# Group statistics of a two-stage convolution kernel: the sum over a group moved from the tensor engine to small transfers through memory

### What is the reference?

```python
def _gn(v, G=32, eps=1e-5):          # each group: 8 channels of one image
    g = v.reshape(B_, G, C_ // G, H_, W_)
    m = jnp.mean(g, axis=(2, 3, 4), keepdims=True)
    s = jnp.var(g, axis=(2, 3, 4), keepdims=True)
    return ((g - m) / jnp.sqrt(s + eps)).reshape(v.shape)

rep = _silu(_bn(_conv(x, w3, 1), g1, b1, m1, v1) + _bn(_conv(x, w1, 0), g2, b2, m2, v2))
y = rep + _conv(x, dw7, 3, groups=DIM) + _conv(x, dwk, K // 2, groups=DIM)   # two depthwise 7x7
_silu(_bn(y, g3, b3, m3, v3))

x = x + _L0_conv_ref(_gn(x), ...)
```

### Which lines change?

The first three chunks are as before. From chunk 3 on, each partition's three numbers (1, mean, variance) are stored to memory by Pool, ahead of the last strip that it normalises; after that strip Pool loads them back, so that every partition gets the 24 numbers of its group's 8 channels. DVE forms the group's mean and variance from them with one aggregation, at channel 1 of the next step, and the scale at channel 2; before, the scale was formed at channel 7 of the step before. Pool's normalising of a chunk starts by so much later. The two matmuls, and the DVE steps between them, are gone for 29 chunks. Small waits of the weight sums are changed to match. In the dense stage PE waits for the two halves of the input channels one at a time for the first tile. In the last tile the residual of the tile before it is added ahead of the last pair of products, and ACT's first activation works on whole planes of the tile.

```diff
+ON_ARRAY = 3
...
+    one = sb(ctx, "channel", [P, 3])
+    mv = one[:, 1:3]
+    group = sb(ctx, "group", [P, CC, 3])
+    gm = sb(ctx, "gm", [P, 2])
...
+        def store_stats(n):
+            pool.wait_ge(q_aggr, n + n - ON_ARRAY + 1)
+            pool.dma_start(bn_d[n], one[:]).then_inc(pieces_stored, 16)
+        def load_stats(n):
+            pool.wait_ge(pieces_stored, 16 * (n - ON_ARRAY + 1))
+            wait(pool, q_var, n)
+            src = bass.AP(bn_d.tensor, bn_d[n].offset, [[CC * 3, B], [0, CC], [1, CC * 3]])
+            pool.dma_start(group[:].rearrange("p c v -> p (c v)"), src).then_inc(group_loaded, 16)
         def normalise(n, s, q):
...
             for k in POOL_STRIPS if n == 0 else range(STRIPS):
+                if n >= ON_ARRAY - 1 and n < CHUNKS - 1 and k == STRIPS - 1:
+                    store_stats(n + 1)
                 dst, src = strip(s, q, k)
...
             if has(n, CHUNKS - 3):
                 normalise(n + 2, s, (q + 2) % X_SLOTS)
+            if has(n, CHUNKS - 4):
+                load_stats(n + 3)
...
-            pe.wait_ge(q_var, n + 3)
+            if j == 0:
+                pe.wait_ge(w_step, 1)
+            else:
+                pe.wait_ge(w_abs, j)
...
-                if has(n, CHUNKS - 4):
-                    if c == CC - 2:
-                        group_mean(n + 3)
-                    if c == CC - 1:
-                        group_var(n + 3)
...
+                if ON_ARRAY - 2 <= n <= CHUNKS - 3 and c == 2:
+                    group_std(n + 2)
                 take_conv(n, m, s, c)
...
-                if has(n, CHUNKS - 4) and c == CC - 1:
-                    group_std(n + 3)
...
+        def group_stats(n, s):
+            dve.wait_ge(group_loaded, 16 * (n - ON_ARRAY + 1))
+            nc.vector.bn_aggr(gm[:], group[:].rearrange("p c v -> p (c v)")).then_inc(q_aggr, 1)
+            dve.wait_ge(q_aggr, n + n - ON_ARRAY + 2)
+            wait(dve, st_stored[s], n // 2 * 16)
+            wait(dve, xp_ready, (n - 1) * STRIPS)
+            nc.vector.tensor_scalar(neg[s][:], gm[:, 0:1], -1.0, None, ALU.mult)
+            nc.vector.tensor_scalar(var[:], gm[:, 1:2], GN_EPS, 1.0 / (XS * XS), ALU.add, ALU.mult).then_inc(q_var, 1)
...
-                if has(n, CHUNKS - 4) and c == 5:
-                    stat_deviation(n + 3, m + 1 + s, 1 - s)
...
                 if has(n, CHUNKS - 4) and c == PIECES - EARLY:
                     stat_pieces_done(n + 3)
+                    wait(dve, pieces_stored, 16 * (n + 2 - ON_ARRAY + 1))
+                    stat_aggregate(1 - s)
                 if has(n, CHUNKS - 2) and c < BLOCKS:
                     take_low(n + 1, 1 - s, c)
                 if has(n, CHUNKS - 4):
                     if c < PIECES - EARLY:
                         stat_piece(r + (q + 3) // 4, (q + 3) % 4, EARLY + c)
-                    if c == PIECES - EARLY:
-                        stat_aggregate(1 - s)
-                    if c == CC - 1:
-                        stat_variance(n + 3)
+                if ON_ARRAY - 2 <= n <= CHUNKS - 3:
+                    if c == 1:
+                        group_stats(n + 2, s)
+                    if c == 2:
+                        stat_scale(n + 2, s)
...
-                if has(n, CHUNKS - 4) and c == CC - 1:
-                    stat_scale(n + 3, 1 - s)
...
-                            for ci in range(CT):
-                                pe.wait_ge(u_low[ci], i // 2)
+                            pe.wait_ge(u_low[0], i // 2)
...
+                            if ci == 1 and start and c == 0 and i in (2, 4):
+                                pe.wait_ge(u_low[1], i // 2)
...
+        def silu_plane(j):
+            src = strided(y[1], j * N3, (W, QUADS), (1, 2), (2, HALF_W))
+            dst = strided(rep[1], j * W, (4 * W, QUADS), (HALF_W, 2), (1, HALF_W))
+            return nc.scalar.activation(dst, src, ACT.Silu, bias=bias1[:, 1:2], scale=scale1[:, 1:2])
...
         def last_silu(i):
-            act.wait_ge(last_rows, i)
-            silu_rows(1, LAST_ROWS[i][0], LAST_ROWS[i][-1] + 1).then_inc(last_first, 1)
+            wait(act, last_rows, i)
+            for j in LAST_ROWS[i]:
+                done = silu_plane(j)
+            done.then_inc(last_first, 1)
...
+                    end = not prepare and c == 1
+                    if before and end:
+                        add_residual(*before)
                     pair(b, h, c, 2)
                     rows(b, h, c)
-                    if before:
+                    if before and not end:
```

More of the change, by code:

```diff
@@ L115, in build @@
     dw_d = nc.dram_tensor("depthwise_out", [C, CELLS, B, CELL], F32, kind="Internal").ap()
+    bn_d = nc.dram_tensor("channel_stats", [CHUNKS, P, 3], F32, kind="Internal").ap()
     st_d = nc.dram_tensor("gn_stats", [B, C, 2], F32, kind="Internal").ap()
@@ L154, in build @@
         first = depthwise(nc, root, sb, sem, bank, pair, mem, weights, consts, dw7, dwk, xc, x3, vec_d, sc_d, dw_d,
-                          st_d)
+                          bn_d, st_d)
         second = dense(nc, root, sb, sem, bank, banks, mem, x3, dw_d, st_d, out3)
@@ L237, in wait, with depthwise @@
         eng.wait_ge(sem, value)
-def depthwise(nc, ctx, sb, sem, bank, pair, mem, weights, consts, dw7, dwk, xc, x3, vec_d, sc_d, dw_d, st_d):
+def depthwise(nc, ctx, sb, sem, bank, pair, mem, weights, consts, dw7, dwk, xc, x3, vec_d, sc_d, dw_d, bn_d,
+              st_d):
     T, A, GS = pair, [bank[0], bank[1], bank[6]], bank[7]
@@ L292, in depthwise @@
     bn = [sb(ctx, f"bn{s}", [P, PIECES, 6]) for s in range(2)]
-    mv = sb(ctx, "mv", [P, 2])
+    one = sb(ctx, "channel", [P, 3])
+    mv = one[:, 1:3]
+    group = sb(ctx, "group", [P, CC, 3])
+    gm = sb(ctx, "gm", [P, 2])
     dev = sb(ctx, "dev", [P, 2])
@@ L320, in depthwise @@
     st_stored = [sem(f"st_stored{s}") for s in range(2)]
+    pieces_stored, group_loaded = sem("pieces_stored"), sem("group_stats_loaded")
     q_pieces, q_aggr, q_gmean = sem("bn_pieces"), sem("bn_aggr"), sem("group_mean")
@@ L382, in gpsimd @@
         nc.gpsimd.memset(ones, 1.0).then_inc(w_ones, 1)
+        nc.gpsimd.memset(one[:, 0:1], 1.0).then_inc(w_ones, 1)
         nc.gpsimd.memset(ones16, 1.0).then_inc(w_ones, 1)
@@ L587, in weight_sum @@
             taps = 3 if j < 6 else CT
-            pe.wait_ge(w_ones, 2)
+            pe.wait_ge(w_ones, 3)
             pe.wait_ge(w_mag, j + 1)
-            pe.wait_ge(q_var, n + 3)
+            if j == 0:
+                pe.wait_ge(w_step, 1)
+            else:
+                pe.wait_ge(w_abs, j)
             for co in range(CT):
@@ L600, in weight_rows @@
             pe.wait_ge(w_diag, 2 * CT)
-            pe.wait_ge(q_var, n + 3)
+            if i == 0:
+                pe.wait_ge(w_abs, W_PARTS)
+            else:
+                pe.wait_ge(w_row, i)
             for co in range(CT):
@@ L630, in step @@
                 if is_step(n, 3) and c == 1:
-                    pe.wait_ge(q_var, 6)
+                    pe.wait_ge(q_var, ON_ARRAY)
                     pe.wait_ge(bn_loaded, 16 * 12)
@@ L1396, in scalar @@
         act.wait_ge(y_part[1], 4 * B)
-        silu_rows(1, 1, 3).then_inc(last_first, 1)
+        last_silu(0)
         last_silu(1)
```

### What does the profiler show before the change?

How to read it: one execution, slowest core, us unless ns; L and a number is a source line. 1 busy time by engine, 2 the same in 40 slices (tenths; PEclk the granted TensorE clock), 3 DMA queues, 4 the chain that set the end, 5 groups by cost and what they waited for, 6 DMA issues and landing times.

```text
span 1661.9 us, 31393 instructions
## 1 busy us (share of the span) xinstructions
PE 1613.5 (97%) x13233; PEld 1125.9 (68%) x13233; DVE 1507.9 (91%) x2006; ACT 958.7 (58%) x1151; POOL 182.3 (11%) x186
## 2 busy tenths in 40 slices
PE   4999999999998999999999999999999999999997
PEld 4999899999984555555555555555555555555554
DVE  7888788899999999999999999999999999999984
ACT  3677677777775555555455455455455455555543
POOL 2433333335330000000000000000000000000000
PEclk9999999999999999999999999999999999999999
DMA  9899999999884554554554454455454455454443
GB/s 242 281 313 317 268 270 291 282 300 297 225 250 150 191 213 166 186 186 157 176 211 182 175 197 158 169 204 196 162 206 162 156 202 210 157 195 177 157 148 124
DMA packets 130448, 345.06 MB, mean 208 GB/s; under 512 B 22762, under 2 KB 89218, under 8 KB 130306
## 3 DMA queue, kind: packets, MB, share of 16 engines
q1 hardware_dynamic: 130306, 343.04, 62.2%
HBM read 239.97 MB, written 103.04 MB: 206 GB/s over the span
## 4 chain that ended last, share of the span: by engine, by line
PE 89%; DVE 5%; DMA 2%; issue 2%; ACT 2%; POOL 0%; DVEq 0%; POOLq 0%
PE banks L1283 67%; PE banks L574 13%; PE banks L552 9%; DMA depthwise_out<-high 2%; DVE high L825 1%; ACT high L664 1%; DVE low L976 0%; PE banks L534 0%; PE banks L529 0%; DVE bn L780 0%; ACT high L673 0%; DVE high L1482 0%; ACT high L1347 0%; DVE high L1441 0%; DVE high L1518 0%
## 5 line engine op out<-in xcount | busy, mean ns | idle before, releaser
L1283 PE MATMUL banks<-high,low 128*128 128x392 f16 x6912 | 1149.4, 328 | 8.1 <-DVE high L1482 5.1
L1283 PEld LDWEIGHTS banks<-high,low 128*128 128x128 f16 x6912 | 669.1, 97 | 488.1 <-issue 6.1
L1347 ACT ACTIVATE high<-high,bias,scale 128x784 f32<-128x784 f32 (+2 forms) x132 | 138.0, 1094 | 390.4 <-DVE high L1528 384.1
L574 PE MATMUL banks<-high 120*128 120x168 f16 (+3 forms) x4608 | 305.4, 219 | 6.1 <-issue 3.1
L574 PEld LDWEIGHTS banks<-high 120*128 120x128 f16 (+1 forms) x4608 | 299.3, 97 | 10.1 <-issue 3.6
L825 DVE TENSOR_TENSOR high<-banks,high 120x1024 f16<-120x1024 f32 x192 | 234.1, 1220 | 32.2 <-ACT high L664 31.5
L664 ACT CAST high<-banks 120x1024 f16<-120x1024 f32 x192 | 194.1, 1011 | 99.2 <-PE banks L552 99.0
L552 PE MATMUL banks<-turn,mid 128*120 128x128 f32 (+1 forms) x1536 | 208.3, 279 | 9.9 <-DVE high L825 6.2
L1307 ACT CAST high<-high 128x1680 f16<-128x1680 f32 x124 | 154.0, 1242 | 96.6 <-DVE high L1469 81.6
L1482 DVE TENSOR_TENSOR high<-high 128x1680 f16<-128x1680 f32 x124 | 181.5, 1463 | 0.0
L552 PEld LDWEIGHTS banks<-turn,mid 128*120 128x120 f32 (+1 forms) x1536 | 164.8, 136 | 12.2 <-DVE high L825 7.7
(11 more groups left out here) (124 smaller groups left out, 834.8 us busy)
## 6 DMA issues: line engine op xcount, KB each, us to landing
low<-in_x_chunks SPq DMA_DIRECT2D x64, 784.0 KB, 15.9
depthwise_out<-high SPq DMA_DIRECT2D x32, 1568.0 KB, 14.5
high<-depthwise_out SPq DMA_DIRECT2D x64, 784.0 KB, 7.2
high<-in_x SPq DMA_DIRECT2D x64, 784.0 KB, 8.8
out<-high SPq DMA_DIRECT2D x63, 784.0 KB, 3.9
high<-band_vectors SPq DMA_DIRECT2D x64, 450.0 KB, 9.0
low<-in_x SPq DMA_DIRECT2D x16, 1624.0 KB, 7.8
mid<-in_x SPq DMA_DIRECT2D x16, 1624.0 KB, 7.8
```

The source lines that it names most:

```text
L574: last = nc.tensor.matmul(dst, D[s][0:size, zd, c, v, :], band[:, r0:r0 + y1 - y0, 0:SW], start=(v == 0 and j == 0), stop=(v == BLOCKS - 1 ...
L1283: last = nc.tensor.matmul(acc, wt[k][:, zw, ci, dx, c * P:(c + 1) * P], U[h][:, zx, ci, PLACE[k], :, 2 * dx:2 * dx + W], start=(n == 0), s ...
L1347: done = nc.scalar.activation(dst, src, ACT.Silu, bias=bias1[:, c:c + 1], scale=scale1[:, c:c + 1])
```

### How long did it take before?

| what | value |
|---|---|
| median time | 1659.78 us (1656.86 to 1666.26) |
| the profiled execution | 1663.75 us, its span 1661.9 us, granted clock 0.995 |
| PE busy | 1613.5 us, 97% of the span |
| DVE busy | 1507.9 us, 91% |
| ACT busy | 958.7 us, 58% |
| POOL busy | 182.3 us, 11%, all in the first 12 of 40 slices |
| matmuls of the depthwise stage (line 574) | 305.4 us |
| turns of the depthwise stage (line 552) | 208.3 us |
| matmuls of the dense stage (line 1283) | 1149.4 us |

### What was predicted before the run?

The prediction took PE to bound the depthwise stage. Matmuls (7.5 us) and last tile (1.2 us) gave 1659.8 - 8.7, or about 1651 us, range 1643 to 1669.

### Faster or slower?

The kernel now needs 6.2% more time.

The changed kernel takes 1762.91 us, the median of 4 runs (1762.64 to 1763.40), beside 1658.32 us for the kernel before; the ratio is 1.0621, with a 95% interval of 1.0597 to 1.0646. It is slower by 104.6 us by the medians. The two profiled executions are 98.9 us apart (spans of 1760.8 and 1661.9 us), since the profiled one of the kernel before took 1663.75 us, 5.4 over this median. In them the whole slowdown lies in the depthwise stage: PE's first matmul of the dense stage starts at 596.76 us, and at 496.82 us before, 99.9 us later. From there to the end the changed kernel takes 1164.0 us (1760.8 - 596.76), where it took 1165.1 us.

The account below looks back on a forecast made before the run.

Parts of the forecast that it names:

- What bounds the stage: Depthwise stage: PE is busy for all of a 50 us stretch, so what leaves its stream should leave the time.
- The price of a matmul: Depthwise stage, 29 chunks: each one-column matmul removed saves 0.13 us, 58 of them 7.5 us.
- The round trip: Each depthwise step: store and load on Pool's own queue take 2 to 3.5 us each, with some 7 us available.
- The rival in the prediction: Depthwise stage: numbers or Pool's last strip about 0.7 us late in 29 steps, about 1671 us; chance of slower 0.21.
- The late scale: Depthwise steps: scale comes near channel 2, Pool's 4.97 us of strips end close to the next turns; no price given.
- The last tile: Dense stage's end: residual's 1.78 us leave DVE's stretch before the last products; 1.2 us counted, first activation included.
- the split wait: Dense stage's start: PE's wait for the two halves of the input channels split; counted as nothing.

### Why was the prediction wrong?

The main cause of the slowdown is that DVE and behind it PE wait in every step for the three numbers' way through memory. With the transfers taken out, constants in place of the group's numbers and all else of the change left, the kernel took 1664.23 us, beside 1664.75 us for the kernel before in the same runs; with the transfers kept but their numbers unread, 1673.77 us; with the numbers read, 1762.91 us against 1658.32 for the kernel before in those runs. The wait is worth 89 us by the difference of the two medians, 96 us if each is taken beside the kernel before of its own runs.

- **What bounds the stage.** The prediction said PE, since PE was busy for all of a stretch of 50 us. That held for the kernel before: with the two one-column matmuls of each step left out and nothing else, it took 7.1 us less (1653.45 beside 1660.54 us, interval 3 to 11). It no longer held after: a loop of latencies sets the step, 17.76 us by its own parts where PE's work had set 14.18.
- **The price of a matmul.** The forecast of 0.13 us each, 7.5 us in all, was right for the kernel before: 7.1 us by the medians, and 0.29 us less for the pair in undisturbed steps.
- **The round trip, the step that failed.** The prediction expected the store and the load to land in "2 to 3.5 us each", and counted some 7 us from the store to the moment DVE wants the numbers. That count was near: with the numbers unread, 7.7 us passed. The landing times were mis-sized: the store took 3.9 us and the load 6.9 us. From the store's issue to DVE's aggregation 10.9 us passed (4.04 + 6.84), near 4 us more than the 7 allowed. So the added work was not in time, and a round took 17.76 us, 3.58 us longer than the 14.18 us of an undisturbed step before. Over the same 28 steps of the profiled executions, with the disturbed steps of before counted, the stage grew by 89.5 us, and by 99.9 us in all. The estimate had no row behind it: the one row of a small transfer, 15.1 us, was set aside because it stood in SyncE's queue behind large ones, and a separate queue was taken for a free one. It isn't free of the traffic. With the large transfers held until the load had landed, the load fell to 4.6 us, and the store, now beside them, rose to 6.9. The transfer engines had a busy share of 0.99 before: the prediction quotes that number and draws nothing from it. Traffic is not all of the miss either: the lowest medians of any run, 3.9 and 4.6 us, are both over 3.5.
  The Trainium skill, on the page "DMA: Bandwidth & Descriptors", section "Anatomy of one DMA — SWDGE (gpsimd) path", gives a fixed cost of about 2.0 us to a transfer issued from GpSimd, most of it the confirmation that the last byte has landed; the lowest medians here are 3.9 us for the store and 4.6 us for the load, and the measurement decides. The same page's section "Queues, rings and completion order" has each transfer engine take turns between the queues that have work for it, packet by packet; the traces agree in direction, with the load at 6.9 us beside large transfers against 4.6 without most of them, and the store at 6.9 us beside them against 3.9 with fewer.
- **The loop.** The rival in the prediction, a round trip or a last strip late by 0.7 us in each step, had the mechanism, DVE and ACT waiting in order and PE behind them, and counted the lateness in full in every step, but with a fifth of its size (3.6 us). It did not follow the dependence round: the next store stands behind the strips, the strips behind the scale, and the scale behind the load. So a late load delays the next store by as much, and the sum of the four parts is the step. With the store put one strip (1.26 us) earlier, store to load rose by 1.0 us, the round fell by only 0.27 us, and the kernel took 1754.86 us, 8 us less than the changed one: the time follows the round.
- **The late scale.** The prediction saw Pool's strips end close to the next turns and gave that no price. Its price is about the gain of the matmuls. Without transfers the kernel came out level with before instead of some 8 us below it. The late strips meet DVE's float32 operations on the weights: the last four took 11.7 us, where four strips take 5.0 us undisturbed and the last four of the kernel before took 7.1. With most of those operations cut from 768 to 24 columns the kernel without transfers took 1650.82 us beside 1660.54; that also takes away work of DVE's own. The Trainium skill, page "SBUF — State Buffer", section "SBUF: two separate sides", says that VectorE and GpSimd share a pair of ports, held for a whole instruction, when the VectorE operation has two inputs in that memory and the GpSimd one reads from it. The trace agrees: 6.5 us of such operations, 6.7 us more for the strips.
- **The last tile and the split wait.** For the last tile 1.2 us were forecast; from PE's last matmul to the end it is 0.8 us less (9.2 to 8.4). The split wait at the dense stage's start was counted as nothing. PE's second pause there fell from 1.42 to 0.28 us, but only 0.3 us of that was left at PE's last matmul (1155.6 us from first to last dense matmul, 1155.9 before).

Together: -7.1 for the matmuls, -1.1 for the dense stage, about +8 for the late strips, about +10 for the transfers' presence and +89 to +96 for the wait for them make 98 to 105 us. Measured were 104.6 us against the kernel before of the same runs (median 1658.32), and 98.2 against its median in the runs of the experiments (1664.75); the unchanged kernel's own medians are that far apart. The +8 is the rest between the run without transfers (-0.5 us) and the two gains, and was shown as a mechanism rather than measured by itself.

### What carries over to other kernels?

A result that goes through memory has its price in latency, not in bytes: take the landing time from a small transfer that runs beside the kernel's own traffic; in this kernel, with the transfer engines at a share of 0.99 before the change, 1.5 and 12 KB took 3.9 to 7.0 us on a queue of their own. Before moving work off the bounding engine, follow the new dependence once round the step and add up its parts; if it closes on itself, the sum is a floor for the step, and it has to be under the present one (here 17.8 us against 14.2). And an engine that was off the path, as Pool was, ran in a gap that others left it: move it later, and look at which operations it will now meet.

### What did the hardware show that was not expected?

- A store of 1.5 KB and a load of 12 KB from Pool's own queue took 3.9 and 6.9 us, and changed to 6.9 and 4.6 us when only the start of the large transfers on another queue was moved. With the loaded numbers unread they took 7.0 and 5.9 us.
- Pool's strip of 1.2 us took 1.9 us (in the run with unread transfers) beside one 0.95 us DVE operation with both inputs in the on-chip memory, and four strips 11.7 us beside 6.5 us of them. DVE's splits of turned blocks, with one input in the matmul banks, did not do so: strips of 1.2 us stand beside them in every step.
- With PE pausing for up to 4.4 us in most steps, the granted clock of the stage, in stretches of 50 us, fell to 0.90 to 0.97 from 1.00, and 18 weight loads after a pause took 2.18 us where they otherwise take 1.19. The chain of work that ended last has no PE in it from 60 to 560 us, so that this set the time is not shown, and not likely.
